# Three of four token tiles on VectorE in the first four states of a chunk, two of four in the others

### What is the reference?

```python
x = x + 0.5 * ffn(layernorm(x))
x = x + ssm(layernorm(x))
x = x + 0.5 * ffn(layernorm(x))

def ffn(x):                      # x_prev: x one token earlier
    xr = mu_r * x + (1 - mu_r) * x_prev
    xk = mu_k * x + (1 - mu_k) * x_prev
    return sigmoid(xr @ W_r.T) * (square(relu(xk @ W_k.T)) @ W_v.T)

def ssm(x):                      # N = 16 states, D = 512
    dt_r, Bm, C = split(x @ x_proj_w.T + x_proj_b, [64, 80])
    dt = softplus(dt_r @ dt_proj_w.T + dt_proj_b)
    dA = exp(dt[..., None] * -exp(A_log))
    dBX = (dt * x)[..., None] * Bm[:, :, None, :]
    h[l] = dA[l] * h[l - 1] + dBX[l]
    return einsum('bldn,bln->bld', h, C)     # sum over the 16 states
```

### What was edited?

In the first four states of each chunk VectorE has tiles 0, 1 and 2 and ScalarE tile 3, and TensorE turns them in the order 0, 1, 3, 2; in the other twelve states the two engines have two tiles each in the order 0, 2, 1, 3, as before. The first tile that ScalarE owns is `tiles_on_vector(m)`, so the accumulating DMA of the first four states carries one tile (tile 3) in place of two. Over a chunk VectorE has 36 tiles and ScalarE 28, where each had 32. The waits that name a unit are rewritten to find it by its tile.

```diff
-SPLIT = 16
+SPLIT = 4
 
 def tiles_on_vector(m):
-    return 2 if m < SPLIT else 1
+    return 3 if m < SPLIT else 2
 
 def tile_of(unit):
     m, q = divmod(unit, TT)
-    return (0, 2, 1, 3)[q] if m < SPLIT else q
+    return (0,1,3,2)[q] if m < SPLIT else (0, 2, 1, 3)[q]
+
+def unit_of(m, t):
+    return next(u for u in range(TT * m, TT * m + TT) if tile_of(u) == t)
...
             def accumulate(j, m):
                 k, first = N * j + m, tiles_on_vector(m)
-                pool.wait_ge(weighed_done, WEIGHED * j + read_of(TT * m + TT - 1))
+                last = max(u for u in range(TT * m, TT * m + TT) if not on_vector(u))
+                pool.wait_ge(weighed_done, WEIGHED * j + read_of(last))
                 if m == SPLIT and m > 0:
-                    pool.wait_ge(summed, SUMS * j + read_of(TT * m - 2))
+                    pool.wait_ge(summed, SUMS * j + read_of(unit_of(m - 1, 2)))
...
                 if m > 0:
-                    dve.wait_ge(summed, SUMS * j + read_of(TT * (m - 1) + 2 * t))
+                    dve.wait_ge(summed, SUMS * j + read_of(unit_of(m - 1, t)))
```

### What did one profiled run look like?

The page is one execution under the profiler, slowest core; times in us unless marked ns, Lnnn a source line. Parts: engine busy times, 40 slices in busy tenths (PEclk is TensorE's granted clock), DMA queues, the critical chain, the costliest instruction groups (busy, mean ns, idle before and its releaser), DMA issues. The chain is left out here.

```text
span 4171.2 us, 52881 instructions
## 1 busy us (share of the span) xinstructions
PE 4026.7 (97%) x16512; PEld 2269.2 (54%) x16512; DVE 3688.0 (88%) x4449; ACT 3448.5 (83%) x6082; POOL 3566.3 (85%) x1932
## 2 busy tenths in 40 slices
PE   6899999999999999999999999999999999999976
PEld 3555555555555555555555555555555555555543
DVE  1889999999999999899999999899999999899892
ACT  4788888888888888888888889888888888888872
POOL 2888889898889898889898889898899898898881
PEclk8899999999999999999999999999999999999988
DMA  2556665666565666565666565666565666565552
GB/s 70 120 123 140 136 134 124 141 141 139 132 142 119 140 141 139 132 140 122 139 139 141 132 143 119 137 143 137 133 144 118 136 145 137 128 145 119 127 131 56
DMA packets 218713, 544.95 MB, mean 131 GB/s; under 512 B 20609, under 2 KB 20865, under 8 KB 218050
## 3 DMA queue, kind: packets, MB, share of 16 engines
q0 software_dynamic: 108544, 335.59, 43.2%
q1 hardware_dynamic: 109890, 205.99, 15.9%
HBM read 171.35 MB, written 34.60 MB: 49 GB/s over the span
## 5 line engine op out<-in xcount | busy, mean ns | idle before, releaser
L478 POOL TENSOR_TENSOR dbx<-u,b_all 128x2048 f32<-128x2048 f32 x512 | 2551.6, 4988 | 49.0 <-DVE h L680 43.5
L680 DVE TENSOR_TENSOR_SCAN h<-dec,state,dbx 128x512 f32<-128x512 f32 x1536 | 1911.2, 1270 | 86.4 <-ACT dec L531 73.7
L531 ACT ACTIVATE dec<-dt,neg_a 128x512 f32<-128x512 f32 x2048 | 1414.0, 699 | 394.3 <-DVE h L680 383.3
L784 PEld LDWEIGHTS h_tok<-eye,h 128*128 128x128 f32 x8192 | 1025.2, 143 | 1061.9 <-issue 890.9
L784 PE MATMUL h_tok<-eye,h 128*128 128x128 f32 x8192 | 1251.0, 277 | 62.6 <-DVE xs L697 41.6
L843 PE MATMUL ring<-mixed,w_k 128*128 128x512 f32 x2048 | 996.7, 598 | 20.9 <-DVE mixed L734 20.9
L843 PE MATMUL ring<-w_r,mixed 128*128 128x512 f32 x2048 | 995.3, 594 | 0.0
L843 PE MATMUL ring<-w_v,key 128*128 128x512 f32 x2048 | 977.8, 593 | 0.0
L618 ACT ACTIVATE weighed<-h_tok,c_tok 128x512 f32<-128x512 f32 x1024 | 707.6, 691 | 193.1 <-PE h_tok L784 168.8
L697 DVE SCALAR_TENSOR_TENSOR xs<-h_tok,c_tok,xs 128x512 f32<-128x512 f32 x1024 | 749.7, 732 | 98.5 <-PE h_tok L784 96.3
L488 POOL DMA_DIRECT2D xs<-weighed x512 | 563.5, 1101 | 239.7 <-DMA xs<-weighed 138.3
(11 more groups left out here) (47 smaller groups left out, 2455.9 us busy)
## 6 DMA issues: line engine op xcount, KB each, us to landing
xs<-weighed POOLq DMA_DIRECT2D x512, 512.0 KB, 5.8
b_all<-scratch_b SPq DMA_DIRECT2D x512, 256.0 KB, 3.3
mixed<-current POOLq DMA_DIRECT2D x128, 512.0 KB, 6.6
xs<-in_x SPq DMA_DIRECT2D x32, 1024.0 KB, 7.6
out_y<-xs SPq DMA_DIRECT2D x32, 1024.0 KB, 8.3
w_k<-in_wk_t SPq DMA_DIRECT2D x1, 1024.0 KB, 7.7
w_r<-in_wr_t SPq DMA_DIRECT2D x1, 1024.0 KB, 9.7
w_v<-in_wv_t SPq DMA_DIRECT2D x1, 1024.0 KB
```

Of the source, the lines that this page charges most:

```text
L478: pool.tensor_tensor(dbx[:, (N * j + n) % DBX_DEEP], u[:], b_n, ALU.mult).then_inc(dbx_ready, 1)
L531: act.activation(dec[:, unit % 2], dt[:, j % 2, g], ACT.Exp, scale=neg_a[:, g, n:n + 1]).then_inc(dec_ready, 1)
L680: dve.tensor_tensor_scan(h[:, (N * j + n) % H_DEEP, g], dec[:, unit % 2], dbx[:, (N * j + n) % DBX_DEEP, g], 0.0 if j % PER_BATCH == 0 els ...
L784: ins = pe.transpose(h_tok[:, unit % 2, g * P:(g + 1) * P], h[:, (N * j + m) % H_DEEP, g, t * P:(t + 1) * P], eye[:])
```

### How fast was the old version?

| | before |
|---|---|
| median of 3 runs | 4173.16 us (4171.85 to 4173.67) |
| profiled execution, its time / its span | 4173.02 us / 4171.2 us |
| mean granted clock of TensorE | 0.979 |
| TensorE matmuls busy | 4026.7 us (97%) |
| VectorE busy | 3688.0 us (88%) |
| ScalarE busy | 3448.5 us (83%) |
| GpSimd busy | 3566.3 us (85%) |
| VectorE sums L697 | 1024, 749.7 us, mean 732 ns |
| ScalarE scalings L618 | 1024, 707.6 us, mean 691 ns |
| accumulating DMAs `xs<-weighed` | 512 of 512 KB as the profile counts them, median 5.8 us to landing |

### What was expected?

TensorE, busy 99.5%, was taken to set the pace. 0.5 us a chunk times 32 chunks, 16 us, plus 1 us in the last chunk, added to 4173 gave 4190 us, with 4166 to 4222 in 8 of 10.

### What happened to the run time?

New time over old: 1.0032, so close to no change.

With three of four tiles on VectorE in the first four states the kernel takes 4185.27 us (median of 19 runs, 4177.8 to 4193.86), against 4172.76 us before (19 runs, 4165.48 to 4183.84): ratio 1.0032, 95% interval 1.0026 to 1.0038. The change costs 12.5 us. The profiled execution took 4186.03 us, its span is 4184.2 us, the mean granted clock 0.981. Single executions of one kernel spread over 16 to 18 us, more than the effect, so the profiles say where time can go and the repeated runs say how much.

The account below looks back on a forecast made before the run.

Parts of the forecast that it names:

- 0.5 us of TensorE waiting in each chunk: VectorE's lateness in states 2 and 3, 0.3 to 1.5 us, passed on to TensorE; taken as 0.5 us a chunk, 16 us over 32.
- TensorE sets the pace, so only where VectorE or ScalarE holds it up does time change: Steady stretch: TensorE busy 99.5%, VectorE 92%, ScalarE 86%; TensorE's work unchanged, so only its waits for the other two matter.
- The additions of states 0 and 1 go into free time, those of 2 and 3 cost: First half of a chunk's scans: 1.5 us goes into VectorE's free 1.9 us; the other 1.5 us meets only 1.0 us.
- It takes 1 MB of accumulating DMA, which no engine on the path waits for: Per chunk, the change removes 1 MB of accumulating DMA; no engine on the path was said to wait for it.
- From there VectorE works without a gap to 1302: After the first four states, VectorE already holds TensorE's transposes up; being 0.3 to 1.5 us later is passed on to TensorE.
- The counter-case: Relieved ScalarE delivers decays sooner, VectorE's waits shrink by over 2.9 us a chunk: 4163 us; faster by over 0.2%: chance 0.20.

### Why was the prediction right, and where its reasons were not?

Predicted were 4190 us, slower, by 0.5 us of TensorE waiting in each chunk; measured are 4185.3 us, 12.5 us more than before, on average 0.4 us a chunk. The direction, the rough size and the carrier (TensorE in wait for VectorE) are right. The account of which part costs is not.

**The main cause.** The change gives VectorE one more addition in the fourth phase of each of a chunk's first four states (a phase is the slot in which TensorE turns one token tile), and VectorE time in that place is what costs. Shown: in the unchanged kernel, one extra VectorE operation of 0.68 us a state in the fourth phase took 4184.9 us against 4172.6 us (ratio 1.0028), the whole loss; the same operation in the second phase took 4171.8 us against 4171.3 us (0.9999).

How it costs is read from the traces, in two parts. In state 1 the fourth phase lies right behind VectorE's wait for the last accumulating DMA of the chunk before, whose landing VectorE's layer norm statistics need. From the end of that wait to the transposition that VectorE's next needed addition lets go there were 4.84 us before and are 5.50 us after. So TensorE is held from landings later than 23.4 us into a step (one pass through the timetable, one chunk) where it used to bear 24.0 us, and a chunk whose DMA lands late costs 0.6 us more. The changed kernel's profile has 11 such chunks in 27 steps: some 6.6 us, by estimate, half of the loss. The other part is steady, 0.2 us in three of four chunks, and is told below.

The shares are not shown by runs. No run has the extra operation in state 1 alone, and one pair of runs speaks against a share of the landing: with VectorE's wait for the landing taken out of both kernels they were still 11.9 us apart (4158.0 and 4169.8 us). In these two a late landing held TensorE by another way, through GpSimd and ScalarE, so the pair doesn't refute the margin, but it doesn't confirm it either.

**"TensorE sets the pace, so only where VectorE or ScalarE holds it up does time change": right.** TensorE's busy time stayed (4026.7 and 4030.4 us), its granted clock too (0.979 and 0.981), and its loads' waits for VectorE's additions rose from 18.7 to 35.2 us in 1,000 us. With the extra additions cut to 64 of 512 columns and all else as changed the kernel took 4171.4 us (1.0002): order, release of the buffers, ScalarE's relief and the smaller DMAs are worth nothing in sum. The order alone took 4171.9 us (0.9998).

**"The additions of states 0 and 1 go into free time, those of 2 and 3 cost": wrong, and this is the step that failed.** With the addition full in states 0 and 1 only, the kernel took 4178.8 us (1.0021); with it full in 2 and 3 only, 4175.3 us (1.0004). The first is a clear loss, the second is not. In a chunk with a timely landing the step holds: VectorE's free 1.9 us there take the work, and in the changed kernel nothing is lost at that place. But I had read the free time of one quiet chunk. In one of three chunks or so of the profiles VectorE spends that time, and more, waiting for a DMA, and what is scheduled behind the wait is then on the path. What counts is whether the work stands between the end of that wait and the addition that TensorE needs next: the operation in the second phase doesn't, and was free.

**"It takes 1 MB of accumulating DMA, which no engine on the path waits for": wrong.** The transfer fell as said (544.95 to 511.40 MB in all), but the landing is exactly what VectorE and GpSimd wait for. With VectorE's wait for it taken away, by statistics of other tiles, the unchanged kernel took 4158.0 us against 4171.0 us (0.9966), about half of it in the last chunk. The DMA waited for isn't one of those that the change made smaller, though: it is that of the last state of the chunk before, whose size the change leaves.

**"From there VectorE works without a gap to 1302 and passes its lateness on": right, but smaller than foreseen.** In the gapless stretch, some 43 to 88 us into a step, what TensorE took above the fastest step rose from 4.8 to 9.6 us over 27 steps. Most of it is one steady figure: 0.19 us in a typical step before, 0.37 us after, and 0.00 to 0.01 us in both in the first chunk of each sequence. There VectorE's scans start from zero and take 1.21 us in place of 1.27 us each, so over 64 scans VectorE has some 4 us more room (an estimate from the two durations). With ScalarE's tile turned last, so that nothing new stands behind the landing wait, the landing margin returned to 24.0 us and the kernel took 4177.7 us (1.0018): part of the loss stays, and the profile puts it there and into the last chunk (9.3 us in the gapless stretch, 3 us more in the end). This share is argued from profiles of one execution each; the intervals of that run and of the changed kernel (1.0026 to 1.0038) just overlap.

**The counter-case, that a relieved ScalarE gives back more than it costs: did not happen.** VectorE's waits for ScalarE's decays fell from 28.4 to 18.6 us in 1,000 us, about 1.2 us a chunk, of the 2.9 us added. But with one extra operation of 0.68 us a state and ScalarE not relieved they fell as well, to 20.9 us: VectorE merely comes later to them.

**Sum.** The two profiles are 13.0 us apart: 5.6 us at 21 to 33 us into a step, where late landings fall, 4.8 us in the gapless stretch, 2.1 us before step 3 (1.5 us of it one more late landing), 0.8 us after step 29. The 5.6 us don't measure the margin: the kernel before had 9 late landings, one of them the outlier of 5.9 us, the kernel after 11. That the total was near the forecast rests partly on luck: the forecast had one term of 0.5 us in every chunk, and there are two, one of 0.2 us in three of four chunks and one of 0.6 us in the chunks with a late landing.

Open: the profiles of the kernels with the changed tile order show waits of VectorE for the landing more often (10 to 16 in 28 steps, but 7 with ScalarE's tile last) than the others (7 to 10). One execution each doesn't settle whether the change also makes landings later. In the 15.6 us in which the last landing falls (about 12 to 27 us into a step), the DMA engines are busy 0.97 of the time before and 0.88 after. The Trainium skill, in DMA: Bandwidth & Descriptors (Queues, rings and completion order), says that each DMA engine takes turns between queues packet by packet. By that rule the store and the load of whole chunks could delay an accumulating DMA; no run here isolates it.

### What carries over to other kernels?

Free time of an engine in a quiet period isn't free in every period: work that stands between the end of a wait for a DMA and the next thing that the pacing engine needs is paid for each time the transfer is late, and the same work two places away may cost nothing. So read several periods of a pipelined kernel, not one, and look for those in which a wait that is usually zero isn't; the average of busy time hides them. When an operation is added in an in-order queue, count the work from the end of each irregular wait to the next thing that the pacing engine needs, and keep that chain short.

### What did the runs show of the hardware?

The same VectorE operation in the same numbers, 0.68 us four times a chunk, cost 0 or 12 us by its place alone, two phases (about 4 us) apart. The landing of one accumulating DMA, at most times early enough to be invisible, came up to 28.3 us into the step where 24.0 us are borne, and in that one chunk cost 5.9 us. And with VectorE's wait for it taken away, a late landing still held TensorE, by GpSimd (4.64 us in wait for it), ScalarE (3.15 us) and VectorE (2.65 us), 2.16 us in the chunk looked at.
